# Output blocks 1 and 2 of a head pair put together, with the key projection behind them, in an eight-core attention and expert kernel

## The chip, the cores and the metric

One Trainium2 chip, all 8 cores, each running the same program on its own sequence. The metric is the time of one execution in device microseconds (us) on the slowest core. Five engines appear: TensorE (PE, its weight loads PEld), VectorE (DVE), ScalarE (ACT), GpSimd (POOL) and SyncE (SP), which issues the DMAs.

## The reference

Each core has one sequence of 512 tokens by 128 features. Layer 0, where the change is, adds attention and a small gated network to the normalized input:

```python
xn = _layernorm(x)
q = einsum('bsm,hmd->bhsd', xn, kernel[0])        # 16 heads of 64
k = einsum('bsm,hmd->bhsd', xn, kernel[1])
v = einsum('bsm,hmd->bhsd', xn, kernel[2])
attn = softmax(einsum('bhsd,bhtd->bhst', q, k) * scale)
out = einsum('bhst,bhtd->bhsd', attn, v)
x = x + out.reshaped @ WO + ffn(xn)
```

Layer 1 (linear attention with a quadratic feature map, and eight experts with top-k choice of tokens) follows on the same core and is not touched.

## The kernel before

The 16 heads of layer 0 are worked in 8 pairs (`PAIRS`), and the 512 queries of a pair in 4 tiles of 128 (`TILES`), so there are 32 units, c = 4n + i. Every engine's order is written out by hand, in one function for each engine, and engines meet at semaphores. A unit goes through these steps:

- `scores(n, i)`, TensorE, L368: six matmuls, three products of high and low halves of queries and keys for each of two heads, into PSUM banks 0 and 1 or 2 and 3.
- `row_max`, VectorE, L669: the maximum of each query's row, over both heads.
- `exps`, ScalarE, L566: the exponentials, to `PR`, with their sums.
- `turn(c)`, TensorE, L384: `PR` is transposed in 16 small matmuls into banks 4 and 5.
- `copy_turned`: bank 4 is copied to `PT` by VectorE (L675), bank 5 by ScalarE (L574).

When all 4 tiles of pair n - 1 are in `PT`, its outputs are made while pair n's scores run: `outputs(n - 1, t)`, L409, multiplies key block t of the values with `PT` for both heads and adds to bank 6, t = 0 to 3. The two matmuls of one block take opposite halves of the array's columns (tile shape 128*64). VectorE then scales bank 6 (`scale_outputs`, L690), and TensorE projects it with `WO` (`project_out`, L426) in the pair after.

Also within pair n, the queries and keys of pair n + 2 are made: `project` (L63, L64, L65 in the helper `split_product`) does three 128x512 matmuls to bank 7. ScalarE copies the high part to `QK` (`stage_high`, L556), and VectorE makes the low part from the difference (`stage_low`, L69 in the helper `low_part`). Bank 7 holds the queries first and then the keys, so the key projection waits for `q_split`, which the queries' low part raises. `k_ready` is raised by the key projection, and ScalarE waits for it in `stage_high(n + 2, 1, 7)`.

ScalarE's order within a pair: exponentials of c, copy of turned c - 1, copy of the inverse sums, exponentials of c + 1, queries' high part, copy of turned c, exponentials of c + 2, **keys' high part**, copy of turned c + 1, exponentials of c + 3, copy of turned c + 2. VectorE's from the third row maximum on: `row_max(c + 2)`, copy of turned c + 1, **keys' low part**, `row_max(c + 3)`, `scale_outputs(n - 1)`, copy of turned c + 2; then in the next pair the row maximum, the inverses of the sums (`invert`, L683), the sum of the projected outputs (`accumulate`, L695), the copy of turned c + 3 and another row maximum. TensorE's `inverse_sums` (L395) waits for that copy.

For n = 1 to 5 there is a pair n + 2 to project. For n = 6 and 7 there is none. At n = 6 the centred query and key weights of layer 1 are made in the place of the query projection (L503), and output blocks 1 and 2 follow on each other.

Of the kernel before, what the change touches and what calls it, by code (L numbers as in the profile page):

```python
# [81 lines left out]
def cols(t):  # L82
    return slice(t * P, (t + 1) * P)
# [105 lines left out]
def layer0(nc, whole, PS, ident, causal, low_rows, CONST, X1, XH2, XL2, RTH, RTL, WVO1, WV1H, WV1L, WQKH, WQKL, WARM,  # L189
# [3 lines left out]
    with ExitStack() as st:  # L193
# [144 lines left out]
        def tensor(pe):  # L338
            xs = XH[:], XL[:]

            def project(w, n, bank, ready):
                c = cols(n)
                split_product(nc, PS[:, bank, :], (w[0][:, c], w[1][:, c]), xs).then_inc(ready, 1)
# [13 lines left out]
            def scores(n, i):  # L357

                r = n % RING
                c = TILES * n + i  # L360
                if i == 0:
                    pe.wait_ge(q_split, n + 1)
                    pe.wait_ge(k_split, n + 1)
                if c >= 2:
                    pe.wait_ge(exp_ready, c - 1)
                for qp, kp in ((1, 0), (0, 0), (0, 1)):
                    for s, half in enumerate(HALVES):
                        last = nc.tensor.matmul(PS[:, 2 * (c % 2) + s, :], QK[half, r, 0, qp, cols(i)], QK[half, r, 1, kp, :],  # L368
                                                start=(qp == 1), stop=(kp == 1))
                last.then_inc(s_ready, 1)  # L370

            def turn(c):

                pe.wait_ge(exp_ready, c + 1)
                if c:
                    pe.wait_ge(ta_copied, c)
                    pe.wait_ge(tb_copied, c)
                if c % TILES == 0 and c >= TILES:
                    pe.wait_ge(r_copied, c // TILES)
                for s in range(2):  # L380
                    for t in range(TILES):
                        a = (TILES * s + t) * DH
                        for r, rows in enumerate(HALVES):
                            last = nc.tensor.transpose(PS[:, 4 + r, a:a + DH], PR[rows, c % 2, s, cols(t)], ident[rows, rows])  # L384
                last.then_inc(t_ready, 1)

            def inverse_sums(n):

                pe.wait_ge(rb_ready, n + 1)
                if n + 1 < PAIRS:  # L390
                    pe.wait_ge(ta_copied, TILES * (n + 1))
                else:
                    pe.wait_ge(exp_ready, UNITS - 1)
                for t in range(TILES):
                    last = nc.tensor.transpose(PS[:, inverse_bank(n), cols(t)], RB[:, t, :, :].rearrange("p s d -> p (s d)"), ident[:])  # L395
                last.then_inc(r_ready, 1)

            def outputs(n, t):

                if t == 0:  # L400
                    pe.wait_ge(ta_copied, TILES * (n + 1))
                    pe.wait_ge(tb_copied, TILES * (n + 1))
                    if n:
                        pe.wait_ge(o_scaled, n)
                    else:
                        pe.wait_ge(ffn_done, 1)
                for s in range(2):
                    h = 2 * n + s
                    last = nc.tensor.matmul(PS[HALVES[s], 6, :], V[:, t, h * DH:(h + 1) * DH], PT[n % 2][:, s, t, :],  # L409
                                            start=(t == 0), stop=(t == TILES - 1), skip_group_check=True)  # L410
                if t == TILES - 1:
                    last.then_inc(o_ready, 1)

            def project_out(n):

                if n == 0:
                    pe.wait_ge(o_in, 16)
                pe.wait_ge(o_scaled, n + 1)
                if n + 3 < PAIRS:
                    pe.wait_ge(k_split, n + 4)  # L420
                elif n + 3 == PAIRS:
                    pe.wait_ge(weights_split, 1)
                else:
                    pe.wait_ge(added, n)
                for t in range(TILES):
                    last = nc.tensor.matmul(PS[:, 7, cols(t)], OT[:, cols(t)], WO[:, n, :], start=True, stop=True)  # L426
                last.then_inc(wo_ready, 1)
# [49 lines left out]
            for n in range(1, PAIRS):  # L477
                c = TILES * n
                scores(n, 0)
                if n >= 2:  # L480
                    project_out(n - 2)
                turn(c - 1)
                scores(n, 1)
                if n == 1:

                    pe.wait_ge(key_done, 1)
                    pe.wait_ge(q_split, 3)
                    for t in range(TILES):
                        last = nc.tensor.matmul(PS[:, 6, cols(t)], KEY[:, cols(t)], WRKV[:, 2, :], start=True, stop=True)
                    last.then_inc(fv_ready, 1)  # L490
                inverse_sums(n - 1)
                if n + 2 < PAIRS:
                    if n >= 2:
                        pe.wait_ge(added, n - 1)
                    else:
                        pe.wait_ge(k_split, 3)
                    project((WQH, WQL), n + 2, 7, q_ready)
                elif n + 2 == PAIRS:

                    pe.wait_ge(qk1_in, 16)  # L500
                    pe.wait_ge(added, n - 1)
                    for f in range(2 * FB):
                        last = nc.tensor.matmul(PS[:, 7, cols(f)], RAW1[:, f, :], centre[:], start=True, stop=True)  # L503
                    last.then_inc(qk1_ready, 1)
                outputs(n - 1, 0)
                turn(c)
                scores(n, 2)
                outputs(n - 1, 1)
                if n + 2 < PAIRS:
                    pe.wait_ge(q_split, n + 3)  # L510
                    project((WKH, WKL), n + 2, 7, k_ready)
                outputs(n - 1, 2)
                turn(c + 1)
                scores(n, 3)
                outputs(n - 1, 3)
                turn(c + 2)
# [140 lines left out]
        def vector(dve):  # L657
# [143 lines left out]
            for half in range(2):  # L801
                c = slice(half * S // 2, (half + 1) * S // 2)
                dve.wait_ge(xh2_ready, half + 1)
                low_part(nc, XL2[:, c], PS[:, TURN_BANKS[half], 0:S // 2], XH2[:, c]).then_inc(xl2_ready, 1)

        return sync, gpsimd, tensor, scalar, vector


# [690 lines left out]
```

## Time and profile before

| | |
|---|---|
| median of 3 runs | 249.17 us |
| all runs | 267.83, 248.7, 249.17 us |
| the profiled execution's own time | 247.2 us |
| its span, slowest core (core 2) | 245.4 us |
| spans of the 8 cores | 244.2 to 245.4 us |
| mean granted TensorE clock of the cores | 0.985 to 0.993 |
| busy: PE, DVE, ACT, POOL | 92%, 77%, 60%, 45% |

The profile shows one execution. Its span runs from the first instruction to the last; its own time is measured around it. Layer 0's pairs 1 to 7 lie roughly between 32 and 125 us from the span's start. A matmul's start is recorded and its end is modelled, so the time that a step takes on TensorE is read here from one start to the next.

### The profile page before, as it was taken

What the parts mean: (1) busy time and instruction counts of PE and PEld (TensorE: products, weight loads), DVE (VectorE), ACT (ScalarE), POOL (GpSimd) and SP (SyncE); (2) the same over time, 40 slices, a digit from 0 to 9 for tenths busy, and PEclk for the clock granted to TensorE, in tenths of its full rate; (3) what the DMA queues carried; (4) which work ended last, traced back from release to release, by engine and by line L of the source; (5) the groups of instructions that cost most, each with busy time, mean ns of one, the idle gap of its engine ahead of it and who ended that gap; (6) DMA issues with size and microseconds to landing.
All of it is one profiled execution on the core that took longest, in us unless ns stands there. A gap on an engine that the chain in (4) does not pass through costs nothing.

```text
span 245.4 us, 4502 instructions; the slowest of 8 cores (244.2 to 245.4 us)
## 1 busy us (share of the span) xinstructions
PE 225.1 (92%) x1676; PEld 147.1 (60%) x1676; DVE 188.6 (77%) x319; ACT 148.4 (60%) x334; POOL 109.9 (45%) x120
## 2 busy tenths in 40 slices
PE   7879999799999999999999878969999999997795
PEld 7647664646455564646466665757576666655585
DVE  2497776949676767878648799899979799579993
ACT  2568665666667594868561984956558485623420
POOL 6250660331501010101011759894986959776542
PEclk9999999999999999999999998997999999999999
DMA  6960032020200000000000000011031200453101
GB/s 123 307 226 3 0 89 85 1 88 0 55 33 3 0 3 1 1 3 0 3 0 4 0 0 0 3 44 43 0 102 29 85 0 4 40 177 98 33 0 43
DMA packets 5652, 10.61 MB, mean 43 GB/s; under 512 B 888, under 2 KB 1400, under 8 KB 5632
## 3 DMA queue, kind: packets, MB, share of 16 engines
q1 hardware_dynamic: 5632, 10.34, 15.3%
q8 instruction: 13, 0.21, 0.4%
q14 instruction: 7, 0.06, 0.1%
HBM read 9.27 MB, written 0.28 MB: 39 GB/s over the span
## 4 chain that ended last, share of the span: by engine, by line
PE 51%; DVE 26%; issue 9%; ACT 6%; DMA 6%; POOL 1%; SPq 0%; DVEq 0%; ACTq 0%; POOLq 0%
PE PS L409 9%; PE PS L975 7%; DVE NMAX L669 5%; PE PS L63 5%; PE PS L384 5%; PE PS L65 4%; PE PS L64 4%; PE PS L368 4%; PE PS L989 3%; DVE PT L675 3%; DVE HL L69 3%; DMA WRAW<-w_qkv 3%; DMA GT<-gate_scratch 2%; PE PS L395 2%; DVE QK L69 2%
## 5 line engine op out<-in xcount | busy, mean ns | idle before, releaser
L566 ACT ACTIVATE PR<-PS,NMAX 128x512 f32<-128x512 f32 x64 | 43.4, 684 | 33.0 <-DVE NMAX L669 33.0
L335 POOL TENSOR_SCALAR RB<-RINV 128x512 f32<-128x512 f32 x8 | 4.9, 618 | 77.3 <-DVE RINV L683 77.3
L669 DVE TENSOR_REDUCE NMAX<-PS 128x2 f32<-128x1024 f32 x32 | 38.9, 1218 | 0.6 <-PE PS L368 0.2
L69 DVE TENSOR_TENSOR HL<-HB,HH 128x512 fp32r<-128x512 f32 x32 | 32.0, 1003 | 6.9 <-POOL HH L1408 6.7
L1153 ACT ACTIVATE HB<-PS,CONST 128x512 f32<-128x512 f32 x32 | 22.0, 692 | 19.2 <-PE PS L65 17.4
L1139 ACT ACTIVATE A<-PS 128x512 f32<-128x512 f32 (+3 forms) x64 | 24.7, 440 | 14.6 <-PE PS L975 14.6
L675 DVE COPY PT<-PS 128x512 f32<-128x512 f32 x32 | 21.8, 683 | 14.8 <-PE PS L384 14.8
L384 PEld LDWEIGHTS PS<-ident,PR 64*128 64x128 f32 x512 | 18.6, 139 | 20.8 <-issue 19.6
L368 PE MATMUL PS<-QK 64*128 64x512 f32 x192 | 30.1, 418 | 0.6 <-DVE QK L69 0.6
L409 PE MATMUL PS<-PT,V 128*64 128x512 f32 x112 | 29.8, 615 | 0.3 <-DVE X L758 0.3
L1435 POOL TENSOR_TENSOR A<-A,causal 128x512 f32<-128x512 f32 x16 | 24.1, 1507 | 8.8 <-ACT A L1139 8.8
L384 PE MATMUL PS<-ident,PR 64*128 64x64 f32 x512 | 22.7, 228 | 1.2 <-ACT PT L574 1.2
L975 PE MATMUL PS<-QP,KL 128*128 128x512 f32 (+3 forms) x64 | 22.9, 369 | 0.4 <-DVE QP L1218 0.3
L975 PE MATMUL PS<-QP,KH 128*128 128x512 f32 (+3 forms) x64 | 20.6, 333 | 0.0
L69 DVE TENSOR_TENSOR QK<-PS,QK 128x512 fp32r<-128x512 f32 x16 | 10.7, 686 | 12.7 <-ACT QK L556 12.6
L574 ACT ACTIVATE PT<-PS 128x512 f32<-128x512 f32 x32 | 19.1, 598 | 1.3 <-PE PS L384 1.3
L975 PEld LDWEIGHTS PS<-QP,KL 128*128 128x128 f32 x64 | 12.6, 197 | 9.7 <-issue 6.0
L368 PEld LDWEIGHTS PS<-QK 64*128 64x128 f32 x192 | 16.2, 188 | 3.4 <-issue 1.4
L63 PE MATMUL PS<-XH,W1L 128*128 128x512 f32 x32 | 13.5, 422 | 1.4 <-ACT HB L1153 1.4
L1408 POOL TENSOR_SCALAR HH<-HB 128x512 fp32r<-128x512 f32 x16 | 12.7, 796 | 3.9 <-ACT HB L1153 3.9
L63 PE MATMUL PS<-HH,W2L 128*128 128x512 f32 (+1 forms) x36 | 14.2, 395 | 0.0
L64 PE MATMUL PS<-HH,W2H 128*128 128x512 f32 (+1 forms) x36 | 13.3, 370 | 0.0
(226 smaller groups left out, 484.3 us busy)
## 6 DMA issues: line engine op xcount, KB each, us to landing
W1R<-w SPq DMA_DIRECT2D x8, 256.0 KB, 2.9
W2R<-w SPq DMA_DIRECT2D x8, 256.0 KB, 3.2
GT<-gate_scratch SPq DMA_DIRECT2D x8, 256.0 KB, 4.4
WRAW<-w_qkv SPq DMA_DIRECT2D x3, 512.0 KB, 7.3
QP<-QT SPq DMA_DIRECT2D x12, 64.0 KB, 2.0
WO<-w_o SPq DMA_DIRECT2D x1, 512.0 KB, 9.8
X<-x SPq DMA_DIRECT2D x1, 256.0 KB, 3.2
RAW<-w_qk SPq DMA_DIRECT2D x1, 256.0 KB, 10.5
```

The lines of the kernel that those rows point to most:

```text
L63: nc.tensor.matmul(out, wl, xh, start=start, stop=False)
L64: nc.tensor.matmul(out, wh, xh, start=False, stop=False)
L69: return nc.vector.tensor_tensor(lo, src, hi.bitcast(F32), ALU.subtract)
L368: last = nc.tensor.matmul(PS[:, 2 * (c % 2) + s, :], QK[half, r, 0, qp, cols(i)], QK[half, r, 1, kp, :], start=(qp == 1), stop=(kp == 1))
L384: last = nc.tensor.transpose(PS[:, 4 + r, a:a + DH], PR[rows, c % 2, s, cols(t)], ident[rows, rows])
L409: last = nc.tensor.matmul(PS[HALVES[s], 6, :], V[:, t, h * DH:(h + 1) * DH], PT[n % 2][:, s, t, :], start=(t == 0), stop=(t == TILES - 1), ...
L566: last = nc.scalar.activation(PR[:, c % 2, s, :], PS[:, 2 * (c % 2) + s, :], ACT.Exp, bias=NMAX[:, c % 2, s:s + 1], accum_out=RSUM[:, c // ...
L669: nc.vector.tensor_reduce(NMAX[:, c % 2, :], PS[:, b:b + 2, :], AX.X, ALU.max, negate=True).then_inc(max_ready, 1)
L675: nc.vector.tensor_copy(turned_half(n, i, 0), PS[:, 4, :].rearrange("p (k q) -> p k q", q=DH)).then_inc(ta_copied, 1)
L975: last = nc.tensor.matmul(PS[:, 2 + i, 0:S - P * t], part[:, g, cols(t)], QP[:, g % 2, 2 * pair + i, P * t:S], start=first, stop=not first)
L1139: nc.scalar.activation(A[g % 2][:, 2 * pair + i, at[t]:at[t + 1]], PS[:, 2 + i, 0:S - P * t], ACT.Square, scale=FEAT ** -0.5).then_inc(sq_ ...
L1435: nc.gpsimd.tensor_tensor(diagonal, diagonal, causal[:].unsqueeze(1).broadcast_to([P, HPG, P]), ALU.mult).then_inc(masked, 1)
```

## The change

In the loop over pairs, the call of output block 2 is moved up, from behind the key projection to the place right behind output block 1. The wait for `q_split` and the projection follow both. `turn(c + 1)` now follows the key projection.

```diff
                 turn(c)
                 scores(n, 2)
                 outputs(n - 1, 1)
+                outputs(n - 1, 2)
                 if n + 2 < PAIRS:
                     pe.wait_ge(q_split, n + 3)
                     project((WKH, WKL), n + 2, 7, k_ready)
-                outputs(n - 1, 2)
                 turn(c + 1)
                 scores(n, 3)
                 outputs(n - 1, 3)
```

On TensorE, in the loop's body at n = 2, from `scores(n, 2)` to `scores(n, 3)`. L409 is an output block, L63 to L65 the key projection, L384 a turn, L368 the scores; x2 counts the program's matmuls. Before:

```order
L368 MATMUL PS<-QK 128x512 x6
L409 MATMUL PS<-PT,V 64x512 x2
L63 MATMUL PS<-XH,WKL 128x512
L64 MATMUL PS<-XH,WKH 128x512
L65 MATMUL PS<-XL,WKH 128x512
L409 MATMUL PS<-PT,V 64x512 x2
L384 MATMUL PS<-ident,PR 128x64 x16
L368 MATMUL PS<-QK 128x512 x6
```

and now, at the same place:

```order
L368 MATMUL PS<-QK 128x512 x6
L409 MATMUL PS<-PT,V 64x512 x4
L63 MATMUL PS<-XH,WKL 128x512
L64 MATMUL PS<-XH,WKH 128x512
L65 MATMUL PS<-XL,WKH 128x512
L384 MATMUL PS<-ident,PR 128x64 x16
L368 MATMUL PS<-QK 128x512 x6
```

The two output blocks stand in one row of four matmuls, and the key projection has moved down by two matmuls, to stand right ahead of the turn. The same five times, for n = 1 to 5. The orders of VectorE, ScalarE, GpSimd and SyncE are those of before.

## Rows read from the trace of the kernel before

**Rows 1.** The page, busy time and share of the span by engine.
```profile
PE 225.1 (92%) x1676; PEld 147.1 (60%) x1676; DVE 188.6 (77%) x319; ACT 148.4 (60%) x334; POOL 109.9 (45%) x120
```

**Rows 2.** Windows: stretch, length, busy time by engine, PEclk, DMA share, GB/s.
```profile
49.60:63.10 13.50, 13.04 (x124) 7.12 (x126) 9.65 (x13) 9.25 (x24) 4.31 (x6) 1.00 0.13 40
...
76.60:90.00 13.40, 12.95 (x123) 7.03 (x123) 9.65 (x13) 9.16 (x24) 0.62 (x1) 1.00 0.01 1
```

**Rows 3.** Chain that ended last, n = 5: start us, us, what.
```profile
92.47 1.01 PE PS L409 x4
...
96.08 0.69 DVE PT L675
...
102.23 0.63 PE PS L395 x4
```

**Rows 4.** Timeline, PE, n = 5: start us, us, engine, line, instruction, tile shape.
```profile
92.41 1.08 PE L409 MATMUL PS<-PT,V 128*64 128x512 f32 x4
93.41 0.51 PE L63 MATMUL PS<-XH,WKL 128*128 128x512 f32 x1
93.76 0.39 PE L64 MATMUL PS<-XH,WKH 128*128 128x512 f32 x1
93.99 0.40 PE L65 MATMUL PS<-XL,WKH 128*128 128x512 f32 x1
94.31 1.08 PE L409 MATMUL PS<-PT,V 128*64 128x512 f32 x4
95.32 0.71 PE L384 MATMUL PS<-ident,PR 64*128 64x64 f32 x16
```

**Rows 5.** Timeline, PE, n = 6, where no projection parts the blocks.
```profile
106.08 1.94 PE L409 MATMUL PS<-PT,V 128*64 128x512 f32 x8
107.95 0.71 PE L384 MATMUL PS<-ident,PR 64*128 64x64 f32 x16
```

**Rows 6.** Timeline, PE, the value projection's last matmul and the first turn.
```profile
19.37 0.40 PE L355 MATMUL PS<-WVL,XH 128*128 128x512 f32 x1
19.70 0.71 PE L384 MATMUL PS<-ident,PR 64*128 64x64 f32 x16
```

**Rows 7.** Timeline, ACT and DVE, n = 5: queries' and keys' high and low parts.
```profile
91.22 0.60 ACT L556 ACTIVATE QK<-PS 128x512 fp32r<-128x512 f32 x1
...
91.86 0.69 DVE L69 TENSOR_TENSOR QK<-PS,QK 128x512 fp32r<-128x512 f32 x1 [2.01 <-ACT QK L556]
...
95.65 0.60 ACT L556 ACTIVATE QK<-PS 128x512 fp32r<-128x512 f32 x1
...
96.08 0.69 DVE L675 COPY PT<-PS 128x512 f32<-128x512 f32 x1 [1.80 <-PE PS L384]
...
96.69 0.68 DVE L69 TENSOR_TENSOR QK<-PS,QK 128x512 fp32r<-128x512 f32 x1
```

**Rows 8.** Timeline, PE and ACT, n = 1: block 1, key projection, keys' high part.
```profile
37.70 1.08 PE L409 MATMUL PS<-PT,V 128*64 128x512 f32 x4
38.71 0.51 PE L63 MATMUL PS<-XH,WKL 128*128 128x512 f32 x1
39.05 0.39 PE L64 MATMUL PS<-XH,WKH 128*128 128x512 f32 x1
39.28 0.40 PE L65 MATMUL PS<-XL,WKH 128*128 128x512 f32 x1
...
40.86 0.59 ACT L556 ACTIVATE QK<-PS 128x512 fp32r<-128x512 f32 x1
```

**Rows 9.** Timeline, layer 1: a third matmul, and the ScalarE instruction waiting for it.
```profile
177.24 0.39 PE L65 MATMUL PS<-XL,W1H 128*128 128x512 f32 x1
...
177.66 0.69 ACT L1153 ACTIVATE HB<-PS,CONST 128x512 f32<-128x512 f32 x1 [0.27 <-PE PS L65]
```

**Rows 10.** Timeline, PEld, n = 5: weight loads of block 2 and `turn`.
```profile
94.31 0.20 PEld L409 LDWEIGHTS PS<-PT,V 128*64 128x64 f32 x4 [0.36 <-issue]
...
95.32 0.57 PEld L384 LDWEIGHTS PS<-ident,PR 64*128 64x128 f32 x16 [0.81 <-issue]
```

## The prediction

> **What bounds the kernel now.** I read the page's busy shares first: TensorE is busy for 92% of a span of 245.4 us [rows 1]. A share over the whole span does not say what a single pair costs, so I then cut layer 0 into its periods. Three of them, cut from one query projection to the next, take 13.50, 13.50 and 13.40 us, with TensorE busy for 13.0 and a granted clock of 1.00, its full level of 2.4 GHz [rows 2]. Third, I read the chain of waits through one period, because it tells which engine is late at the edited place. It runs on TensorE from the query projection through output block 0, `turn(c)`, `scores(n, 2)`, block 1, the key projection, block 2 and `turn(c + 1)`. Only there does it pass to VectorE, whose copy of the turned tile at 96.08 waits for `turn(c + 1)`; VectorE holds it to the end of the period, where the transposes of the inverse sums at 102.23 wait for VectorE [rows 3]. So the edited stretch is on the chain from its first to its last instruction, and what TensorE saves there reaches the end of the period, unless something else that `turn(c + 1)`'s followers need comes later.
>
> **The change, part by part.** No instruction is added or removed. On TensorE, block 2 moves ahead of the key projection, for five pairs (n = 1 to 5). VectorE, ScalarE, GpSimd and the DMA queue keep their orders, and no DMA is issued by what moves. Two terms and one cover follow.
>
> *Term 1, the outputs.* At n = 5, block 1 starts at 92.41 and the key projection at 93.41: 1.00 us. Block 2 starts at 94.31 and `turn` at 95.32: 1.01 us. Together 2.01 us for 2 x 4 records [rows 4]. (A record is half of one fp32 matmul, so the four stand for two matmuls of the program.) The trace has the joined case already: at n = 6 there is no projection, the eight records stand in one row, and from their start at 106.08 to `turn` at 107.95 it is 1.87 us [rows 5]. So the second four cost 1.87 - 1.00 = 0.87, and being first after another tile shape costs the rest: joining saves 2.01 - 1.87 = 0.14 us. The tile shapes in these rows are 128*64 for the outputs, 128*128 for a projection, 64*128 for scores and turns.
>
> *Term 2, the key projection's own edges.* It was entered from the outputs and still is: 93.41 to 93.76 is 0.35, then 0.23 [rows 4]. It was left towards an output block, 93.99 to 94.31, 0.32 us; it will be left towards a turn, which the edited stretch does not show. The nearest row is the value projection, of the same shapes, which is followed by `turn(0)`: 19.37 to 19.70, 0.33 us [rows 6]. That is a loss of 0.01. Its bounds: all of the joined saving lost here (+0.14), or the wait for a new shape gone entirely, when the third matmul would take 0.23 as the second does (-0.09). I take +0.01, since that row has the same two shapes in the same order.
>
> So `turn(c + 1)` at n = 5 would start at 92.41 + 1.87 + 0.35 + 0.23 + 0.33 = 95.19 instead of 95.32. That is 0.13 us for a pair, and 5 x 0.13 = 0.65 us in all.
>
> *The cover: keys that come later.* Their third matmul would start at 92.41 + 1.87 + 0.35 + 0.23 = 94.86 instead of 93.99, so the keys are ready 0.87 us later, at 94.86 + 0.40 = 95.26. I cost this at nothing. What hides it is ScalarE, which does the exponentials of tile c + 2 first and reaches the copy of the keys at 95.65 [rows 7]; those exponentials hang on `scores(n, 2)`, which the edit does not touch. The room is 0.39 us. In the first pair, with its start at 37.70 and steps of 1.87, 0.34 (38.71 to 39.05) and 0.23, the keys are ready at 40.54, against a copy at 40.86 [rows 8]: 0.32 us. A third matmul's recorded end and the ScalarE instruction that waits for it stand 0.03 us apart elsewhere (177.24 + 0.39 = 177.63, then 177.66) [rows 9], so the room is not spent by the signal. Behind the copy, VectorE's low part of the keys starts 0.64 us after the copy does (91.22 to 91.86, for the queries) and was at 96.69; it will be wanted at 96.56. The copy may therefore start as late as 95.92 without any loss. If that cover were gone, VectorE would stand still at the low part, with the row maximum of tile c + 3, the scaling of the outputs and the next turned copy queued behind it; ScalarE's exponentials of c + 3 and TensorE's next turns wait for those.
>
> Where the stall of VectorE before `turn(c + 1)` shrinks, nothing else is late next: its copy, the low part, the row maximum and the scaling all follow on each other, and the whole rest of the period moves by the same 0.13. The wait for the queries' low part, which stood between blocks 1 and 2, now stands behind block 2; that low part is done at 91.86 + 0.69 = 92.55 [rows 7], before the projection in either order, so it neither costs nor gives.
>
> *The sum.* The profiled execution took 247.2 us, with a span of 245.4 and 1.8 around it. Less 0.65 it would take 246.55. That execution lies about 2 below the median shown, 249.17; the two of the three runs that lie together (248.7 and 249.17) have a mean of 248.9. A new measurement should look like them: 248.9 - 0.65 is 248.3.
>
> TensorE's idle weight loader is the sign of what a change of shape costs: in front of an output block it stood idle for 0.36 us, and in front of a turn for 0.81 [rows 10]. The Trainium skill (TensorEngine Tiling (Array Packing), Key Properties) says that a change of tiling mode drains the array, while a change of tile within a mode does not. The trace agrees, with 1.87 against 2.01 us. Another rule of it speaks against the edit, and is the first rival.
>
> **The rivals.** (a) *Nothing is saved.* Weights are loaded ahead of the running matmuls at a change of shape too, so the 0.14 in the rows of n = 6 is of another origin (no projection stands near it), or the exit of term 2 costs it again. For it: all these are modelled ends and start times only to a hundredth. Against it: the two entries of four are 1.00 and 1.01, the eight 1.87, and the loader's idle time. It gives 247.2 for the profiled execution and 248.9 for a new measurement. The Trainium skill (TensorE: Matmul & The Clock Gate, The mechanism) has the rule: weight loads are pulled ahead of matmuls in flight where they go to other rows or the background buffer. By that rule alone joining gives nothing; the 0.36 us of idle loader does not bear it out here.
>
> (b) *The keys come too late, and it is slower.* The place is ScalarE's copy of the keys, behind the exponentials of tile c + 2. It decides from the point where that copy starts after 95.92, 0.66 us after the modelled end of the projection, and the whole gain is gone at 0.79. For it: the ends of matmuls are modelled. Against it: the 0.03 of [rows 9]. Its price, if the keys were released a further length of the projection's three matmuls (0.35 + 0.23 + 0.32 = 0.90) late: the copy starts at 96.16, the low part at 96.80 instead of 96.69, +0.11 for a pair and +0.55 in all: 247.75 for the profiled execution, 249.45 against the 248.9.
>
> (c) *The exit is free too.* If the key projection's last matmul hands over in 0.23, a pair saves 0.13 + 0.10 = 0.23, and five 1.15: 246.05 for the profiled execution, 247.75 against the 248.9. For it there is only that nobody has measured this exit in this stretch; against it [rows 6].
>
> **How the numbers follow.** The forecast, 0.65 saved, has 0.80; (a) 0.11; (b) 0.05; (c) 0.04. The range starts at 246.2, a little below the profiled execution's own 247.2 less 0.65, since a new measurement may lie where that execution lay, and ends at 249.9, above (b)'s 249.45 by what separates those two runs (0.47). All four cases move the time by less than 0.5%, and 2%, about what a measurement of this kernel can tell from no change, is 5.0 us. That would take 1 us a pair, which no row offers on either side. So within 2% gets 0.97, faster by more 0.01, slower by more 0.02: the keys' lateness could grow by more than I count, the gain could not.
>
> **What would show it right or wrong.** Right: from the start of output block 1 to `turn(c + 1)` 2.78 us instead of 2.91; one row of eight output records of 1.87; the key's third matmul to the turn 0.33; VectorE's idle time before its copy of c + 1 falling from 1.80 to 1.67; the low part of the keys still with no idle before it; a period of 13.37 instead of 13.5; and layer 1 unchanged in length. Wrong: idle before ScalarE's copy of the keys or VectorE's low part (then it is b); eight records of 2.0 us (a); a period that shortens on TensorE but not in length, which would mean that another engine's chain stood level with this one.

## The result and the profile after

| | before | changed |
|---|---|---|
| median of 17 runs each | 247.54 us | 246.37 us |
| lowest | 246.83 us | 245.79 us |
| the profiled execution's own time | 247.2 us | 246.32 us |
| its span, slowest core | 245.4 us | 244.5 us |

The ratio is 0.9953, with a 95% interval of 0.9936 to 0.9971: 1.17 us less by the medians, and 0.7 to 1.6 us by the interval. That is faster, and far within 2%. Of the eleven experiments below four have no ratio, since one ran three times only and in three most executions were disturbed by a lower clock on one die, so the verdicts rest on layer 0, as the median over the cores of the trace that were spared.

The windows of the changed kernel, cut at the transposes of the inverse sums (the columns are those of [rows 2]):

```profile
47.89:61.23 13.34, 12.88 (x123) 7.22 (x123) 9.54 (x14) 9.25 (x25) 4.30 (x6) 1.00 0.11 41
61.23:74.58 13.35, 12.88 (x123) 7.21 (x123) 9.66 (x14) 9.25 (x25) 3.72 (x4) 1.00 0.12 41
74.58:87.93 13.35, 12.88 (x123) 7.21 (x123) 9.65 (x14) 9.25 (x25) 0.62 (x1) 1.00 0.01 1
87.93:101.28 13.35, 12.88 (x123) 7.21 (x123) 9.66 (x14) 9.25 (x25) 0.62 (x1) 1.00 0.01 2
```

The same cuts in the kernel before:

```profile
48.25:61.75 13.50, 13.03 (x123) 7.12 (x123) 9.54 (x14) 9.26 (x25) 4.31 (x6) 1.00 0.13 40
...
88.74:102.23 13.49, 13.03 (x122) 7.11 (x123) 9.65 (x14) 9.25 (x25) 0.62 (x1) 1.00 0.01 2
```

A period is 0.15 us shorter, TensorE is busy for 0.15 less in it, VectorE and ScalarE are busy for as long as before. With the first period (14.48 against 14.63), the five from n = 1 to n = 5 take 67.87 us on this core instead of 68.61: 0.74 less. From core to core of one kernel this sum varies by no more than 0.1.

The timeline of TensorE at n = 5 in the changed kernel answers to [rows 4]:

```profile
91.60 1.94 PE L409 MATMUL PS<-PT,V 128*64 128x512 f32 x8
93.46 0.50 PE L63 MATMUL PS<-XH,WKL 128*128 128x512 f32 x1
93.80 0.39 PE L64 MATMUL PS<-XH,WKH 128*128 128x512 f32 x1
94.03 0.40 PE L65 MATMUL PS<-XL,WKH 128*128 128x512 f32 x1
94.36 0.71 PE L384 MATMUL PS<-ident,PR 64*128 64x64 f32 x16
```

The two blocks stand in one row of eight records and take 1.86 us, 91.60 to 93.46. The keys take 0.34, 0.23 and, towards the turn, 0.33. From the start of block 1 to the turn it is 2.76 us, and it was 2.91.

ScalarE and VectorE in the same place, which answers to [rows 7]:

```profile
94.84 0.59 ACT L556 ACTIVATE QK<-PS 128x512 fp32r<-128x512 f32 x1
...
95.12 0.69 DVE L675 COPY PT<-PS 128x512 f32<-128x512 f32 x1 [1.65 <-PE PS L384]
...
95.73 0.68 DVE L69 TENSOR_TENSOR QK<-PS,QK 128x512 fp32r<-128x512 f32 x1
```

The keys are ready at 94.03 + 0.40 = 94.43, and ScalarE reaches their copy at 94.84: 0.41 of room. In the first pair the same room is 40.65 - (39.92 + 0.40) = 0.33. Neither engine has idle time in front of the keys' steps. VectorE's wait before its copy is 1.65 us, where it was 1.80. The weight loader's idle time in front of the turn is now the shorter one, since a projection and not an output block stands ahead of it:

```profile
94.36 0.57 PEld L384 LDWEIGHTS PS<-ident,PR 64*128 64x128 f32 x16 [0.36 <-issue]
```

**Outside layer 0.** Layer 1, from its first matmul to the end of a core's span, takes as long as before on cores with the same granted clock. Over the thirteen profiles of this document, 33 cores that keep the full clock through layer 1 take 109.4 to 110.4 us (109.8 in the mean), and 60 on which it falls once or twice for a short time take 110.7 to 111.5 (111.0). These are windows of the changed kernel, core 2 first and core 6 below it:

```profile
165.00:170.00 5.00, 4.98 (x23) 3.81 (x24) 4.49 (x7) 4.04 (x8) 2.98 (x4) 1.00 0.23 52
```

```profile
165.00:170.00 5.00, 4.87 (x17) 3.97 (x18) 4.48 (x7) 3.14 (x6) 2.42 (x3) 0.66 0.23 52
```

On core 6 the granted clock fell in it to the lower of its two levels, 1.2 GHz, for most of the 5 us. The stretch ahead of it, 160 to 165 us, has TensorE busy for only 2.57 of 5 us, but on core 2, which kept its clock, for 2.46. Many cores have a second fall 20 us earlier, with 0.66 in the mean of 145 to 150 us (five of the eight cores of before). A core with both has a mean clock of 0.985 or 0.986, one with the later fall alone mostly 0.993, and layer 1 takes both equally long (111.0 and 111.1 us). So the 1.3 us over a core at full clock belong to the later fall.

In the profiled execution of before all eight cores have the later fall, in that of the changed kernel four of eight. Over the compared executions for which each core's clock is on record, a mean clock below 0.995 is found on 60% of cores for the changed kernel (77 of 128), on 74% for the kernel before (236 of 320, in other comparisons and partly on other chips), and on 69% (22 of 32) when the changed kernel was run again. That share does not explain the 0.4 us between the layer-0 saving of 0.74 and the timed 1.17: the slowest of eight cores counts, and it was one with a fall in 19 of these 20 executions of the changed kernel and in all 40 of before.

A rarer case could explain it. In three profiles (keys behind the turn, two and two, one pair) one core has the later fall twice as long, with a mean clock of 0.979, and its layer 1 takes 112.1 to 112.4 us. A core with a mean clock below 0.98 was the slowest in 16 of the 40 executions of before, which took 248.9 us in the mean, against 247.9 for the other 24; in the 20 executions of the changed kernel there is none. 16/40 of 1.0 us would be 0.4. But the case is not tied to the old order, as it is also found with the keys first (3 of 8 executions) and with two and two (2 of 9), and for the executions of before in the first comparison the cores' clocks are not on record. Where the 0.4 us come from stays open.

### The profile page after: what moved, and what is told of

It reads as the page before. It is cut to its first block, busy times and chain, and to the rows that moved or that the text cites. A ratio compares the mean times of both kernels' runs of the same rounds, so it can differ in the third digit from the quotient of the medians.

```text
span 244.5 us, 4502 instructions; the slowest of 8 cores (242.3 to 244.5 us)
## 1 busy us (share of the span) xinstructions
PE 223.4 (91%) x1676; PEld 146.9 (60%) x1676; DVE 188.7 (77%) x319; ACT 148.3 (61%) x334; POOL 111.1 (45%) x120
## 4 chain that ended last, share of the span: by engine, by line
PE 51%; DVE 26%; issue 9%; ACT 6%; DMA 5%; POOL 1%; SPq 0%; DVEq 0%; ACTq 0%; POOLq 0%
PE PS L409 9%; PE PS L975 7%; DVE NMAX L669 5%; PE PS L63 5%; PE PS L384 5%; PE PS L65 4%; PE PS L64 4%; PE PS L368 4%; PE PS L989 3%; DVE PT L675 3%; DVE HL L69 3%; DMA WRAW<-w_qkv 3%; DMA GT<-gate_scratch 2%; DVE QK L69 2%; PE PS L395 2%
## 5 line engine op out<-in xcount | busy, mean ns | idle before, releaser
L69 DVE TENSOR_TENSOR HL<-HB,HH 128x512 fp32r<-128x512 f32 x32 | 32.5, 1020 | 6.9 <-POOL HH L1408 6.7
L368 PE MATMUL PS<-QK 64*128 64x512 f32 x192 | 30.1, 418 | 0.6 <-DVE QK L69 0.6
L384 PEld LDWEIGHTS PS<-ident,PR 64*128 64x128 f32 x512 | 18.6, 139 | 18.6 <-issue 17.3
L409 PE MATMUL PS<-PT,V 128*64 128x512 f32 x112 | 28.7, 611 | 0.3 <-DVE X L758 0.3
L1435 POOL TENSOR_TENSOR A<-A,causal 128x512 f32<-128x512 f32 x16 | 25.1, 1571 | 7.7 <-ACT A L1139 7.7
L384 PE MATMUL PS<-ident,PR 64*128 64x64 f32 x512 | 22.7, 228 | 1.2 <-ACT PT L574 1.2
L975 PE MATMUL PS<-QP,KL 128*128 128x512 f32 (+3 forms) x64 | 22.3, 360 | 1.2 <-DVE QP L1218 1.1
L368 PEld LDWEIGHTS PS<-QK 64*128 64x128 f32 x192 | 16.3, 188 | 3.4 <-issue 1.4
L63 PE MATMUL PS<-XH,W1L 128*128 128x512 f32 x32 | 13.5, 422 | 1.4 <-ACT HB L1153 1.4
L63 PE MATMUL PS<-HH,W2L 128*128 128x512 f32 (+1 forms) x36 | 14.3, 397 | 0.3 <-DVE HL L69 0.3
```

The lines of the kernel that those rows point to most:

```text
L63: nc.tensor.matmul(out, wl, xh, start=start, stop=False)
L69: return nc.vector.tensor_tensor(lo, src, hi.bitcast(F32), ALU.subtract)
L975: last = nc.tensor.matmul(PS[:, 2 + i, 0:S - P * t], part[:, g, cols(t)], QP[:, g % 2, 2 * pair + i, P * t:S], start=first, stop=not first)
L1435: nc.gpsimd.tensor_tensor(diagonal, diagonal, causal[:].unsqueeze(1).broadcast_to([P, HPG, P]), ALU.mult).then_inc(masked, 1)
```

## The experiments

All of them change only the order of calls in the loop body over pairs. The edits are shown against the kernel before. The sum of five periods, n = 1 to 5, from the trace, is the number to compare: 68.61 us before, 67.9 changed. Timelines are of one core each, so their times differ from run to run by the start of the core's span.

| run | five periods, us | against before | ratio of times, 95% interval |
|---|---|---|---|
| changed kernel, first comparison | 67.88 | -0.73 | 0.9953 (0.9936 to 0.9971) |
| a0_changed | 67.88 | -0.73 | 0.9933 (0.9888 to 0.9979) |
| e1_split_keys | 69.57 | +0.96 | none |
| e2_keys_first | 68.75 | +0.14 | 1.0009 (0.9981 to 1.0038) |
| e3_keys_behind_turn | 67.99 | -0.62 | 0.9956 (0.9928 to 0.9985) |
| e4_blocks_2_3 | 66.55 | -2.06 | 0.9885 (0.9818 to 0.9953) |
| e5_blocks_0_1_2 | 67.73 | -0.88 | none |
| e6_keys_behind_scores | 71.72 | +3.11 | none |
| e7_two_and_two | 66.55 | -2.06 | 0.9945 (0.9914 to 0.9976) |
| e8_mixed | 66.55 | -2.06 | 0.9897 (0.9841 to 0.9952) |
| e9_early_turn | 67.41 | -1.20 | 0.9918 (0.988 to 0.9956) |
| e10_one_pair | 68.46 | -0.15 | none |

### The changed kernel again

No edit. 

> The changed kernel itself, again beside the kernel before on one chip. Theory A (one change of tile shape fewer in each of five pairs, on the chain): block 1 to turn(c + 1) 2.76 us against 2.91, a period of 13.35 against 13.50, about 0.74 less in layer 0, and 0.7 to 0.8 of the timed difference. Rival C (part of the timed difference of 1.17 between the medians comes from somewhere else, layer 1 and its clock): layer 0 as in A, and a timed difference that is not the same as in the first comparison, anywhere from 0 to 1.6.

Layer 0 came out the same to a hundredth or two, and the timed ratio, 0.9933, has an interval of 0.2% to 1.1% that holds both 0.74 and 1.17 us. It does not tell the two apart.

### One part alone: the change in a single pair

```diff
                 outputs(n - 1, 1)
+                if n == 3:
+                    outputs(n - 1, 2)
                 if n + 2 < PAIRS:
                     pe.wait_ge(q_split, n + 3)
                     project((WKH, WKL), n + 2, 7, k_ready)
-                outputs(n - 1, 2)
+                if n != 3:
+                    outputs(n - 1, 2)
```

> The change at n = 3 alone. Theory A: of the periods between the transposes of the inverse sums only the one that begins at n = 3 shortens, 13.35 against 13.50, and those of n = 1, 2, 4 and 5 stay at 14.63, 13.50, 13.50 and 13.50: what is saved in a pair is kept and hands nothing on. Rival (the saving depends on a neighbouring pair being shifted as well): the shortening is not 0.15, or another period moves.

The windows of n = 2, 3 and 4:

```profile
49.92:63.41 13.49, 13.02 (x123) 7.12 (x123) 9.55 (x14) 9.24 (x25) 4.30 (x6) 1.00 0.13 40
63.41:76.75 13.34, 12.88 (x122) 7.20 (x123) 9.65 (x14) 9.24 (x25) 3.70 (x4) 1.00 0.15 41
76.75:90.26 13.51, 13.04 (x123) 7.13 (x123) 9.67 (x14) 9.26 (x25) 0.62 (x1) 1.00 0.00 1
```

Only the edited period moved, by 0.15. The saving is local and additive: five pairs are five times one.

### The suspected cost doubled: the key projection split around block 2

```diff
                 if n + 2 < PAIRS:
                     pe.wait_ge(q_split, n + 3)
-                    project((WKH, WKL), n + 2, 7, k_ready)
+                    kc = cols(n + 2)
+                    nc.tensor.matmul(PS[:, 7, :], WKL[:, kc], XH[:], start=True, stop=False)
                 outputs(n - 1, 2)
+                if n + 2 < PAIRS:
+                    nc.tensor.matmul(PS[:, 7, :], WKH[:, kc], XH[:], start=False, stop=False)
+                    nc.tensor.matmul(PS[:, 7, :], WKH[:, kc], XL[:], start=False, stop=True).then_inc(k_ready, 1)
                 turn(c + 1)
```

> The key projection is split around block 2, so that there is one more visit to each shape than before. Theory A: block 1 1.00, first key matmul 0.35 + 0.10, block 2 1.01, second key matmul 0.35, third 0.33: 3.14 us to turn(c + 1) against 2.91 before, so 0.23 more in a pair, and 1.15 more in five. The keys' third matmul is ready 0.30 later than before, inside the 0.39 of room, so nothing is added on ScalarE. Rival B (what helps is only that the keys stand right ahead of the turn, and a change of shape costs nothing): the last key matmuls stand ahead of the turn here too, so 2.76 and 0.7 faster than before.

TensorE at n = 4, from block 1 to the turn (L512, L515 and L516 are the three key matmuls):

```profile
78.92 1.08 PE L409 MATMUL PS<-PT,V 128*64 128x512 f32 x4
...
79.92 0.51 PE L512 MATMUL PS<-XH,WKL 128*128 128x512 f32 x1
...
80.36 1.08 PE L409 MATMUL PS<-PT,V 128*64 128x512 f32 x4
...
81.37 0.50 PE L515 MATMUL PS<-XH,WKH 128*128 128x512 f32 x1
...
81.70 0.40 PE L516 MATMUL PS<-XL,WKH 128*128 128x512 f32 x1
82.03 0.57 PEld L384 LDWEIGHTS PS<-ident,PR 64*128 64x128 f32 x16 [0.36 <-issue]
82.03 0.71 PE L384 MATMUL PS<-ident,PR 64*128 64x64 f32 x16
```

The steps are 1.00, 0.44, 1.01, 0.33 and 0.33: 3.11 us against the 3.14 expected, and 0.20 more than before in a pair. The last key matmuls stand right ahead of the turn here as in the changed kernel, and it is slower by 0.96 us. So their place is not what helps; the number of changes of shape is what costs. From block 1 to the turn there are two in the changed kernel, three before and four here (one more visit to the projection's shape, and not to each shape as the expectation puts it), and it takes 2.76, 2.91 and 3.11 us. The last 0.20 us are those of the split alone, since nothing else differs from the kernel before.

### Joined, but with the keys first

```diff
                 scores(n, 2)
-                outputs(n - 1, 1)
                 if n + 2 < PAIRS:
                     pe.wait_ge(q_split, n + 3)
                     project((WKH, WKL), n + 2, 7, k_ready)
+                outputs(n - 1, 1)
                 outputs(n - 1, 2)
                 turn(c + 1)
```

> The key projection goes ahead of both blocks: blocks 1 and 2 are joined and the keys are not late. Theory A: as many changes of shape as in the changed kernel, so scores(n, 2) to turn(c + 1) is as long, but the keys' first matmul stands where the queries' low part is only just being made (VectorE from 91.86 to 92.55 against a start at 92.41), so TensorE waits some 0.2 us: 0 to 0.15 gained in a pair, 0 to 0.7 in five. Rival B (what helps is the keys right ahead of the turn): nothing gained or slower by the wait.

The lines of n = 4:

```profile
77.99 0.94 PE L368 MATMUL PS<-QK 64*128 64x512 f32 x6
...
78.32 0.69 DVE L69 TENSOR_TENSOR QK<-PS,QK 128x512 fp32r<-128x512 f32 x1 [2.02 <-ACT QK L556]
...
79.07 0.50 PE L63 MATMUL PS<-XH,WKL 128*128 128x512 f32 x1
...
79.96 1.94 PE L409 MATMUL PS<-PT,V 128*64 128x512 f32 x8
...
81.83 0.71 PE L384 MATMUL PS<-ident,PR 64*128 64x64 f32 x16
```

It gained nothing and lost 0.14 us over the five periods, just outside what theory A allowed (0 to 0.7 gained); the period alone is also what rival B foretold, and does not tell them apart. The timeline does. The scores start at 77.99 and the keys at 79.07, 1.08 us later, where the scores are otherwise followed after 0.88: the wait of 0.20 for the queries' low part (78.32 + 0.69 = 79.01) came as reckoned, and eats the join. The keys, then the joined blocks, take 79.07 to 81.83, 2.76 us, the same as the changed kernel's stretch in the other order. So the order within the stretch is free (here the blocks stand ahead of the turn, and not the keys), and only this wait makes it matter: block 1 ahead of the keys fills it.

### The cover broken: the keys behind the next scores

```diff
                 outputs(n - 1, 1)
+                outputs(n - 1, 2)
+                turn(c + 1)
+                scores(n, 3)
                 if n + 2 < PAIRS:
                     pe.wait_ge(q_split, n + 3)
                     project((WKH, WKL), n + 2, 7, k_ready)
-                outputs(n - 1, 2)
-                turn(c + 1)
-                scores(n, 3)
                 outputs(n - 1, 3)
```

> As the changed kernel, but with the key projection moved on behind turn(c + 1) and scores(n, 3). The cover is broken on purpose: the keys are ready 1.87 + 0.5 + 0.9 + 0.34 + 0.23 + 0.40 = 4.2 us after block 1 starts, ScalarE's copy at 3.24 has to wait for 1.0, the low part starts 0.65 later than before. Theory A with the cover as reckoned (room of 0.66 after the changed kernel's keys): 0.6 us longer in a pair than before, 3.2 us in five, with idle time of ScalarE ahead of its copy of the keys ended by the third key matmul. Rival (the keys' arrival does not matter, other waits are longer): no slower than the changed kernel.

ScalarE and VectorE wait for the keys, in the timeline of n = 5:

```profile
98.98 0.40 PE L65 MATMUL PS<-XL,WKH 128*128 128x512 f32 x1
...
99.41 0.60 ACT L556 ACTIVATE QK<-PS 128x512 fp32r<-128x512 f32 x1 [0.92 <-PE PS L65]
...
100.04 0.69 DVE L69 TENSOR_TENSOR QK<-PS,QK 128x512 fp32r<-128x512 f32 x1 [1.58 <-ACT QK L556]
```

The signal takes 99.41 - 99.38 = 0.03 us, as in [rows 9]. ScalarE stands idle for 0.92 us (1.0 expected), the period is 0.62 longer than before, and the five are 3.11 longer (3.2 expected). The mechanism of my slower rival exists, and its price was reckoned rightly. The keys are ready 4.24 us after block 1 starts, and in the changed kernel 2.83, on the near side of the edge.

### The cover just reached: the keys behind the turn

```diff
                 outputs(n - 1, 1)
+                outputs(n - 1, 2)
+                turn(c + 1)
                 if n + 2 < PAIRS:
                     pe.wait_ge(q_split, n + 3)
                     project((WKH, WKL), n + 2, 7, k_ready)
-                outputs(n - 1, 2)
-                turn(c + 1)
                 scores(n, 3)
```

> As the changed kernel, with the keys behind turn(c + 1) and ahead of scores(n, 3). The keys are ready 1.87 + 0.53 + 0.34 + 0.23 + 0.40 = 3.37 us after block 1, ScalarE's copy at 3.24 waits for 0.15, while the turn comes 1.0 sooner than before. Theory A with the cover as reckoned: the low part starts at 4.04 instead of 4.28, 0.24 gained in a pair, 1.2 us in five, 0.5 more than the changed kernel. Rival (scores(n, 3), now 0.8 later, hold VectorE's row maximum): no gain over the changed kernel, or slower than it.

Half of what was expected: 0.62 instead of 1.2 us. At n = 4 the turn starts at 80.70 and the keys at 81.35, 0.65 us later and not the 0.53 that a turn takes when scores of the same shape follow. That is the change of shape that I had left out of this expectation, 0.12 of a pair. The keys are then ready at 82.32, and ScalarE, which has been through with its exponentials, waits for them:

```profile
82.35 0.60 ACT L556 ACTIVATE QK<-PS 128x512 fp32r<-128x512 f32 x1 [0.15 <-PE PS L65]
```

From block 1 (78.83) to VectorE's low part of the keys (82.98) it is 4.15 us, against 4.28 before and 4.04 reckoned. So this order gains 0.13 a pair by another way, the turn early and the keys at the very edge, and comes within 0.1 us of the changed kernel over the five.

### The join put at another place: blocks 2 and 3

```diff
                     project((WKH, WKL), n + 2, 7, k_ready)
-                outputs(n - 1, 2)
                 turn(c + 1)
                 scores(n, 3)
+                outputs(n - 1, 2)
                 outputs(n - 1, 3)
```

> Block 2 goes behind scores(n, 3) and is joined with block 3; the keys stay behind block 1, as early as before. Theory A: the joined blocks cost 1.87 here too; turn(c + 1) starts 1.91 us after block 1 (1.00 + 0.35 + 0.23 + 0.33), 1.00 sooner than before. VectorE is then no longer held by the turn but by ScalarE's copy of the keys at the old place: low part 0.40 sooner, which is what a pair gains, 2.0 us in five. Rival (TensorE bounds the whole period): only the 0.14 of the join shows, 0.7 us in five.

The timeline at n = 5:

```profile
90.94 1.08 PE L409 MATMUL PS<-PT,V 128*64 128x512 f32 x4
...
92.84 0.71 PE L384 MATMUL PS<-ident,PR 64*128 64x64 f32 x16
...
93.60 0.69 DVE L675 COPY PT<-PS 128x512 f32<-128x512 f32 x1 [0.79 <-PE PS L384]
...
94.18 0.60 ACT L556 ACTIVATE QK<-PS 128x512 fp32r<-128x512 f32 x1
94.24 0.20 PEld L409 LDWEIGHTS PS<-PT,V 128*64 128x64 f32 x4 [0.37 <-issue]
94.24 1.94 PE L409 MATMUL PS<-PT,V 128*64 128x512 f32 x8
...
94.81 0.69 DVE L69 TENSOR_TENSOR QK<-PS,QK 128x512 fp32r<-128x512 f32 x1 [0.52 <-ACT QK L556]
```

The turn comes 1.90 us after block 1 (1.91 expected). VectorE's idle time ahead of the copy of the turned tile falls from 1.80 to 0.79 us, and it now waits for 0.52 us at the low part of the keys, for ScalarE; the low part starts 3.87 us after block 1 instead of 4.28, and the period is 13.10 instead of 13.50. The five gain 2.06 us (2.0 expected).

### Was it the join or the early turn?

For n = 1 to 5, block 2 stands right behind the early turn, apart from block 3:

```diff
-                outputs(n - 1, 2)
-                turn(c + 1)
+                if n + 2 < PAIRS:
+                    turn(c + 1)
+                    outputs(n - 1, 2)
+                else:
+                    outputs(n - 1, 2)
+                    turn(c + 1)
                 scores(n, 3)
```

> turn(c + 1) is put right behind the keys, and block 2 behind it, apart from block 3, for n = 1 to 5; no two blocks are joined and there is one change of shape more than before. Theory A' (in the run with blocks 2 and 3 joined it was the early turn that gained 0.40 a pair, up to ScalarE's copy of the keys, and not the join): the low part of the keys starts 0.40 sooner, TensorE's later steps stand just where they did (turn(c + 2) 5.33 after block 1, as before) and still in time, so 0.35 to 0.40 a pair, 1.8 to 2.0 us over the five periods. Rival (it was the fewer changes of shape): one change more, 0.1 a pair slower than before.

The lines of n = 5 (L673 is the row maximum here):

```profile
94.64 0.96 PE L368 MATMUL PS<-QK 64*128 64x512 f32 x6
...
94.96 0.69 DVE L69 TENSOR_TENSOR QK<-PS,QK 128x512 fp32r<-128x512 f32 x1 [0.52 <-ACT QK L560]
...
95.65 1.23 DVE L673 TENSOR_REDUCE NMAX<-PS 128x2 f32<-128x1024 f32 x1
```

Neither theory as it stood. The early turn alone gives 1.20 of the 2.06 us. The low part starts early (3.88 us after block 1), but the scores of tile 3, which now come behind block 2 and one more change of shape, end 95.60, and VectorE's row maximum starts at 95.65 where it could have at 95.56; it comes late for the next scores' maximum too (98.05, and it could have started at 97.99). My expectation had said that TensorE's later steps would still be in time; they were not, by 0.09 and 0.06 us a pair; with 0.22 gained that leaves 0.03 of the 0.40 for which I have no row. With the join, in the run before, TensorE is fast enough for the whole 0.40.

### More joins

Block 0 behind `scores(n, 2)` as well:

```diff
-                outputs(n - 1, 0)
                 turn(c)
                 scores(n, 2)
+                outputs(n - 1, 0)
                 outputs(n - 1, 1)
+                outputs(n - 1, 2)
                 if n + 2 < PAIRS:
                     pe.wait_ge(q_split, n + 3)
                     project((WKH, WKL), n + 2, 7, k_ready)
-                outputs(n - 1, 2)
```

> Block 0 is moved behind scores(n, 2) too, so that blocks 0, 1 and 2 follow on each other, for n = 1 to 7. Theory A: three blocks cost 1.00 + 0.87 + 0.86 = 2.73, one change of shape fewer again: turn(c + 1) 0.28 sooner than before, 1.4 us in five pairs and up to 0.28 more in the two without keys. Rival (the keys, 0.7 later than before, or ScalarE's copy of the inverse sums that turn(c) now waits for, take it back): no gain over the changed kernel.

The lines of n = 4 (L581 is the copy of the inverse sums):

```profile
74.89 0.60 ACT L581 ACTIVATE RT<-PS 128x512 f32<-128x512 f32 x1
...
75.16 0.40 PE L65 MATMUL PS<-XL,WQH 128*128 128x512 f32 x1
...
75.63 0.68 PE L384 MATMUL PS<-ident,PR 64*128 64x64 f32 x15
...
77.03 2.79 PE L409 MATMUL PS<-PT,V 128*64 128x512 f32 x12
```

The rival was right in the main: 0.88 instead of 1.4. Twelve records take 2.73 us (77.03 to 79.76), as reckoned, but `turn(c)` starts 0.47 us behind the query projection's last matmul (75.16 to 75.63) instead of 0.33. Of what it waits for in the code, ScalarE's copy of the inverse sums comes last; it ends at 74.89 + 0.60 = 75.49. Block 0 had covered that wait, which eats the second join: a later period is 13.33 or 13.34 us against 13.35, and 0.09 of the 0.15 us gained over the changed kernel lie in the first. The period at n = 7 grew from 10.84 to 11.43 us, which makes this order slower than the changed kernel over layer 0.

Two and two, for all pairs: blocks 0 and 1 joined ahead of the keys, blocks 2 and 3 behind `scores(n, 3)`.

```diff
-                outputs(n - 1, 0)
                 turn(c)
                 scores(n, 2)
+                outputs(n - 1, 0)
                 outputs(n - 1, 1)
...
-                outputs(n - 1, 2)
                 turn(c + 1)
                 scores(n, 3)
+                outputs(n - 1, 2)
                 outputs(n - 1, 3)
```

> Blocks 0 and 1 joined, then the keys, turn(c + 1), scores(n, 3), and blocks 2 and 3 joined. If TensorE bounds the period, this is the best: two changes of shape fewer, and 0.28 a pair. If ScalarE's and VectorE's order bounds it once the turn is early (as in the run with blocks 2 and 3 joined), it gains about 0.40 a pair, no more than that run does, about 2 us in all.

66.55 us, exactly the sum with blocks 2 and 3 alone. The number is that of the expectation's second theory, but the run does not test it, since the second join saves nothing on TensorE either: at n = 5, `turn(c + 1)` starts 5.57 us behind the transposes of the inverse sums in both runs. Again `turn(c)` starts 0.48 us behind the query projection's last matmul, where block 0 follows it after 0.33. At n = 7 it costs 0.6 us (11.33 against 10.72).

### The version that the runs point to

```diff
-                outputs(n - 1, 2)
-                turn(c + 1)
-                scores(n, 3)
+                if n != PAIRS - 2:
+                    turn(c + 1)
+                    scores(n, 3)
+                    outputs(n - 1, 2)
+                else:
+                    outputs(n - 1, 2)
+                    turn(c + 1)
+                    scores(n, 3)
                 outputs(n - 1, 3)
```

> Blocks 2 and 3 joined behind scores(n, 3), as in the run of that name, but n = 6 keeps the order of before (blocks 1 and 2 joined), since that run's period from n = 6 was 12.50 against 12.37. Theory A: five periods as there, 66.55 in all, the sixth 12.37, the seventh 10.72: 2.1 + 0.1 less than before, 2.2 us in layer 0. Rival (the period of n = 6 is longer because of what comes before it): 12.50 again, 2.1 in all.

13.10 us a period, 12.36 for n = 6 and 10.72 for n = 7: 2.2 us less in layer 0 than before, as expected. Its ratio is 0.9897 (0.9841 to 0.9952), and by layer 0 it is 1.5 us ahead of the changed kernel.

## Why the prediction came out as it did

- *What bounds the place.* Right. The whole stretch from the query projection to `turn(c + 1)` is on the chain, and what TensorE saved there reached the end of each period, in full and without touching the next pair (13.34 in the one edited period, 13.49 and 13.51 around it).
- *Term 1, the join.* Right: 0.14 expected, and the eight records took 1.86 instead of 1.87.
- *Term 2, the keys' edges.* Right within a hundredth: 0.34 and 0.23, and 0.33 towards the turn as in [rows 6]. The pair saved 0.15 instead of 0.13, five 0.74 instead of 0.65: a hundredth in the joined blocks and one in the entry of the keys, five times over.
- *The cover of the keys.* Right: 0.39 of room expected, 0.41 found, and 0.33 in the first pair for 0.32. The two runs that moved the keys further found the edge where it had been reckoned, once the 0.12 us of a change of shape that one expectation left out is put in, and the signal's 0.03 us.
- *Rival (a), nothing saved, with the rule that weights are loaded ahead at a change of shape too.* Excluded by the eight records of 1.86 us and a period 0.15 shorter, and by the split keys, where one more change of shape cost 0.20 us a pair. The Trainium skill (TensorEngine Tiling (Array Packing), Key Properties) says that a change of tiling mode drains TensorE, and a change of tile within a mode does not. The trace agrees: a change shows as idle time of the weight loader, 0.36 or 0.81 us, and as 0.1 to 0.2 us on TensorE's start-to-start times. The loader's idle time is a sign of a change and not its price: ahead of the turn it went from 0.81 to 0.36 us, and what the matmuls there gained was 0.15.
- *Rival (b), keys too late.* Did not happen here, and does happen with the keys ready 1.4 us later than in the changed kernel: 3.11 us slower than before.
- *Rival (c), a free exit.* Excluded by the 0.33.
- *The size of the timed gain.* Here the prediction was short: 0.65 us forecast, 1.17 measured, with 0.7 at the near end of the interval. Layer 0 accounts for 0.74. For the other 0.4 the forecast had no term, as it said that layer 1 would keep its length; on cores with the same clock it does. How much of the 0.4 is due to the cores below 0.98 of the clock, which make an execution 1.0 us longer and are missing from the changed kernel's 20, and how much to the measurement's own spread, stays open.
- *A reading.* The third of the periods, 13.40 us, was cut a tenth short by hand. Cut at the transposes of the inverse sums, all four are 13.49 or 13.50. The sum does not use it.
- *The level.* 248.3 stood on two timed runs with a mean of 248.9; 17 runs have a median of 247.54. That is 1.4 us, more than the change itself, and is why the measured 246.37 lies close to the low end of 246.2.

## What to carry to other kernels

Count how often TensorE changes its tile shape in a loop, and put work of one shape together where another engine's wait does not need it apart: here one change less was worth 0.15 us, kept in full because TensorE was on the chain there. Then ask which engine waits at the place, and give it the step that it waits for first; moving block 2 behind the turn that VectorE waited for, and joining it there, gained nearly three times as much as joining it where it stood. What is delayed by such a move has a room that can be read from the trace beforehand, as start of the reader less end of the writer.

## What was not expected of the hardware

- A change of shape does not cost the same at each edge: a turn followed by scores of its own shape takes 0.52 to 0.53 us, followed by an output block or a projection 0.64 to 0.65 (the scores too go to other banks and read other tiles, so it is not that which costs); a projection's matmul followed by another takes 0.23, by a turn or an output block 0.32 to 0.33.
- The granted clock falls to 0.66 in the mean of the 5 us from 165 us on in some cores of an execution and not in others of the same execution, after the same program. It costs such a core about 1.3 us of layer 1, more than the 0.74 us that the change saves in layer 0. The earlier fall, near 145 us and to the same level, costs nothing that shows in layer 1's length.
